# FFN silu taken unit by unit from f32, and the weight maximum finished in the last K pass

**Trace summary.** One profiled execution on the slowest core, in us unless ns is written; L12 is line 12 of the kernel. 1 busy time (PEld: TensorE's weight loads), 2 busy tenths in 40 slices (PEclk: granted clock), 3 DMA queues, 4 the chain that ended last, 5 costly groups with the idle time before them and its releaser, 6 DMA issues.

```text
span 864.0 us, 11026 instructions; the slowest of 8 cores (860.4 to 864.0 us)
## 1 busy us (share of the span) xinstructions
PE 811.1 (94%) x4034; PEld 384.9 (45%) x4115; DVE 420.3 (49%) x495; ACT 234.7 (27%) x296; POOL 38.6 (4%) x73
## 2 busy tenths in 40 slices
PE   0489999999999999999999999999998999999997
PEld 0244544454444444444444444444443444444443
DVE  3551353021591366445574537462847877444443
ACT  3482545122211121111211111211143444480000
POOL 1001100000100000000000000000010000300000
PEclk9999999999999999999999999999999999999999
DMA  8858997060330651813716436002048452999541
GB/s 207 236 99 175 236 234 136 1 97 1 53 58 1 94 154 58 173 72 87 163 67 132 112 110 110 1 7 91 2 123 202 163 195 97 172 249 232 186 162 74
DMA packets 26068, 104.13 MB, mean 121 GB/s; under 512 B 2464, under 2 KB 6688, under 8 KB 19872
## 3 DMA queue, kind: packets, MB, share of 16 engines
q0 software_dynamic: 13056, 33.56, 25.5%
q1 hardware_dynamic: 12960, 69.86, 24.4%
HBM read 128.57 MB, written 8.39 MB: 159 GB/s over the span
## 4 chain that ended last, share of the span: by engine, by line
PE 87%; DMA 4%; DVE 3%; ACT 3%; issue 2%; another core or an unknown queue 0%; DVEq 0%; ACTq 0%; SPq 0%; POOLq 0%
PE pm L762 25%; PE pm L781 25%; PE pm L872 13%; PE pm L697 9%; PE pm L793 9%; PE kvp L733 2%; DMA xf<-x 2%; ACT xn L347 1%; PE kvp L793 1%; PE pt L680 1%; DMA WQ<-wq 1%; DMA m_cst<-consts 1%; DVE m_bst L464 1%; PE pt L718 1%; DVE m_dd L492 1%
## 5 line engine op out<-in xcount | busy, mean ns | idle before, releaser
L781 PE MATMUL pm<-WV,XT 128*128 128x512 bf16 x1000 | 228.2, 379 | 1.3
L762 PE MATMUL pm<-WK,XT 128*128 128x512 bf16 x1004 | 222.4, 379 | 1.1
L762 PEld LDWEIGHTS pm<-WK,XT 128*128 128x128 bf16 x1024 | 100.0, 98 | 119.9
L781 PEld LDWEIGHTS pm<-WV,XT 128*128 128x128 bf16 x1024 | 98.3, 98 | 110.5
L697 PE MATMUL pm<-XT,WQ 128*128 128x512 bf16 x498 | 113.4, 383 | 4.5 <-DVE XT L478 3.2
L492 DVE RECIPROCAL m_dd<-m_dd 128x512 f32<-128x512 f32 x32 | 107.3, 3352 | 3.3
L414 ACT ACTIVATE KS<-m_Kt,m_decf 128x512 bf16<-128x512 f32 x64 | 46.0, 721 | 194.9 <-DVE m_Kt L587 194.9
L872 PE MATMUL pm<-QO,XT 128*128 128x512 bf16 x438 | 96.5, 379 | 0.5
L587 DVE TENSOR_TENSOR m_Kt<-pm,m_bkB 128x512 f32<-128x512 f32 x64 | 43.8, 688 | 100.4 <-PE pm L762 99.7
L421 ACT CAST m_Vx<-pm 128x512 bf16<-128x512 f32 x64 | 37.7, 589 | 189.2 <-PE pm L781 185.8
L697 PEld LDWEIGHTS pm<-XT,WQ 128*128 128x128 bf16 x512 | 49.9, 99 | 62.8 <-issue 6.8
(11 more groups left out here) (89 smaller groups left out, 479.1 us busy)
## 6 DMA issues: line engine op xcount, KB each, us to landing
xf<-x SPq DMA_DIRECT2D x16, 1024.0 KB, 11.2
WM<-ws SPq DMA_DIRECT2D x16, 1024.0 KB, 5.7
WS<-ws SPq DMA_DIRECT2D x16, 1024.0 KB, 5.0
WQ<-wq POOLq DMA_DIRECT2D x16, 512.0 KB, 16.2
WK<-wk POOLq DMA_DIRECT2D x16, 512.0 KB, 16.5
WV<-wv POOLq DMA_DIRECT2D x16, 512.0 KB, 13.0
xres<-xT SPq DMA_DIRECT2D x16, 512.0 KB, 10.2
yT<-outF SPq DMA_DIRECT2D x16, 512.0 KB, 3.3
```

The lines of the kernel that those rows point to most:

```text
L762: m = E.matmul(out=pm[u % 4][:, :], lhsT=XT[:, kc * SEQ + tc * 128:kc * SEQ + (tc + 1) * 128], rhs=WK[:, kc * 512:(kc + 1) * 512], start=( ...
L781: m = E.matmul(out=pm[u % 4][:, :], lhsT=XT[:, kc * SEQ + tc * 128:kc * SEQ + (tc + 1) * 128], rhs=WV[:, kc * 512:(kc + 1) * 512], start=( ...
```

**Old kernel.**

| | before |
|---|---|
| median of 3 runs | 865.82 us (865.42 to 866.42) |
| profiled execution, its time | 865.51 us |
| span of the slowest core (core 0) / of all cores | 864.0 us / 860.4 to 864.0 us |
| granted TensorE clock of the cores | 0.997 to 1.000 |
| TensorE matmul busy | 811.1 us (94%) |
| VectorE busy | 420.3 us (49%) |
| ScalarE busy | 234.7 us (27%) |
| chain that ended last | PE 87%, DMA 4%, DVE 3%, ACT 3% |

**Computes.**

```python
xn = _layernorm(x)                                   # x: (4, 2048, 2048)
Q, K, V = relu(proj(Wq)), relu(proj(Wk)), proj(Wv)   # 16 heads of 128
KV, Ksum = einsum('bhnd,bhne->bhde', K*decay, V), (K*decay).sum(2)
s = (Q KV / (Q Ksum + 1e-6)) @ Wo.T + bo
scale = max(abs(weight))
f = (layernorm(xn) @ sign(weight).T) * scale * gamma + beta
x_out = x + s * silu(f)
```

**Change tried.** Silu is no longer a loop of 32 operations behind the blocks. VectorE writes each finished sum in f32 back into the buffer that held the intermediate sum (`E1`, `E2`, `E5`), and ScalarE takes silu from there, or for the fourth unit from PSUM, into `gT` (bf16, the room of `gRaw`), inside the loop of the blocks. The copies into these buffers in the next block now wait for silu, not for the addition. The four operations that finish the maximum stand behind groups 3 and 4 of the last K pass and use bank `pt[1]` of the attention instead of `kvp`, with `gsc` ready before the blocks begin.

```diff
@@ -81,7 +81,7 @@
         WV = at("WV", (128, KC * 512), BF16, R3_O)
         WQ = [at(f"WQ{i}", (128, D), BF16, R3_O + 4096 * i) for i in range(4)]
         KS = at("KS", (128, TT * 512), BF16, R3_O + 16384)
-        gRaw = at("gRaw", (128, KC * TOWN), BF16, R3_O)
+        gT = at("gT", (128, KC * TOWN), BF16, R3_O)
         SG = [at(f"SG{i}", (128, D), BF16, SG_O + 4096 * i) for i in range(2)]
         WM = at("WM", (128, D), F32, SG_O)
         R12B = at("R12B", (128, TOWN), F32, SG_O)
@@ -201,6 +201,10 @@
             return ("v_ev" if ps % 2 else "k_add"), TT * (ps // 2) + tc + 1
 
         O_BANK = (0, 2, 3, 1)
+
+        def gate_done(n):
+
+            return ("g11", "g12", "g21", "g22")[n % 4], n // 4 + 1
 
         def max_after(dt, tc):
 
@@ -375,10 +379,19 @@
                 E.sign(out=sign_tile(b % 2, 0), in_=WS[0][:, :].rearrange("p (k c) -> p k c", c=1024)
                        ).then_inc(sem["sg1"], 1)
 
+            def gate(n, src, name):
+
+                do = n // 2
+                E.activation(out=gT[:, n * 512:(n + 1) * 512], in_=src, func=AF.Silu, scale=gsc[:, do:do + 1],
+                             bias=cst[:, C_BET + do:C_BET + do + 1]).then_inc(sem[name], 1)
+
             def c21(b):
                 E.wait_ge(sem["f4"], b + 1)
-                n = 2 * (2 * b + 1)
-                E.copy(out=gRaw[:, n * 512:(n + 1) * 512], in_=pm[b % 2][:, :]).then_inc(sem["c21"], 1)
+                gate(4 * b + 2, pm[b % 2][:, :], "g21")
+
+            def c22(b):
+                E.wait_ge(sem["c22"], b + 1)
+                gate(4 * b + 3, Ebuf["E5"][:, :], "g22")
 
             E.wait_ge(sem["c_in"], 16)
             E.activation(out=decf[:, :], in_=cst[:, C_POS:C_POS + TT], func=AF.Exp,
@@ -425,14 +438,17 @@
                         sign2(0)
                     if dt == NDT - 1 and tc == 13:
                         sign1(0)
+            E.wait_ge(sem["mc"], 5)
             for b in range(NB):
                 E.wait_ge(sem["f1"], b + 1)
                 if b:
-                    E.wait_ge(sem["c11"], b)
+                    E.wait_ge(sem["g11"], b)
                 E.copy(out=Ebuf["E1"][:, :], in_=pm[b % 2][:, :]).then_inc(sem["e1"], 1)
+                if b:
+                    c22(b - 1)
                 E.wait_ge(sem["f5"], b + 1)
                 if b:
-                    E.wait_ge(sem["c22"], b)
+                    E.wait_ge(sem["g22"], b)
                 E.copy(out=Ebuf["E5"][:, :], in_=pm[2 + b % 2][:, :]).then_inc(sem["e5"], 1)
                 if b:
                     c21(b - 1)
@@ -440,21 +456,16 @@
                     sign2(b + 1)
                 E.wait_ge(sem["f6"], b + 1)
                 if b:
-                    E.wait_ge(sem["c12"], b)
+                    E.wait_ge(sem["g12"], b)
                 E.copy(out=Ebuf["E2"][:, :], in_=pm[b % 2][:, :]).then_inc(sem["e2"], 1)
                 if b + 1 < NB:
                     sign1(b + 1)
+                E.wait_ge(sem["c11"], b + 1)
+                gate(4 * b, Ebuf["E1"][:, :], "g11")
+                E.wait_ge(sem["c12"], b + 1)
+                gate(4 * b + 1, Ebuf["E2"][:, :], "g12")
+            c22(NB - 1)
             c21(NB - 1)
-            E.wait_ge(sem["mc"], 5)
-            E.wait_ge(sem["c11"], NB)
-            E.wait_ge(sem["c12"], NB)
-            E.wait_ge(sem["c22"], NB)
-            E.wait_ge(sem["c21"], NB)
-            for n in range(NU):
-                do = n // 2
-                g = gRaw[:, n * 512:(n + 1) * 512]
-                E.activation(out=g, in_=g, func=AF.Silu, scale=gsc[:, do:do + 1],
-                             bias=cst[:, C_BET + do:C_BET + do + 1]).then_inc(sem["silu"], 1)
 
 
         def vec_prog(E):
@@ -546,9 +557,8 @@
                 minus_or_plus(s_sum(par, 3), a_half(par, 0, 1), s_sum(par, 1), ALU.subtract, "ss")
                 minus_or_plus(s_sum(par, 2), a_half(par, 0, 0), a_half(par, 1, 0), ALU.subtract, "ss")
 
-            def c_out(b, name, bank, e, n):
-                E.tensor_tensor(out=gRaw[:, n * 512:(n + 1) * 512], in0=bank, in1=Ebuf[e][:, :],
-                                op=ALU.add).then_inc(sem[name], 1)
+            def c_out(name, bank, e):
+                E.tensor_tensor(out=Ebuf[e][:, :], in0=bank, in1=Ebuf[e][:, :], op=ALU.add).then_inc(sem[name], 1)
 
             stats(0)
             scales(0)
@@ -592,6 +602,17 @@
                     i = max_after(dt, tc)
                     if i is not None:
                         absmax(i)
+                    if dt == NDT - 1 and tc == 3:
+                        E.wait_ge(sem["mc_mm"], 1)
+                        E.tensor_copy(out=s11r[0:1, 0:128], in_=pt[1][0:1, 0:128]).then_inc(sem["mc"], 1)
+                        E.wait_ge(sem["mc"], 2)
+                        E.reduce_max(out=s11r[0:1, 128:129], in_=s11r[0:1, 0:128], axis=AX.X).then_inc(sem["mc"], 1)
+                    if dt == NDT - 1 and tc == 4:
+                        E.wait_ge(sem["mc_mm"], 2)
+                        E.tensor_copy(out=s11c[:, :], in_=pt[1][:, 128:129]).then_inc(sem["mc"], 1)
+                        E.wait_ge(sem["mc"], 4)
+                        E.tensor_scalar(out=gsc[:, :], in0=cst[:, C_GAM:C_GAM + KC], scalar1=s11c[:, :],
+                                        scalar2=None, op0=ALU.mult).then_inc(sem["mc"], 1)
                     if n == 2:
                         for j in range(2):
                             E.wait_ge(sem["r12_mm"], j + 1)
@@ -632,36 +653,27 @@
                 pair(8 * (NDT - 1) + b)
                 E.wait_ge(sem["f2"], b + 1)
                 E.wait_ge(sem["e1"], b + 1)
-                c_out(b, "c11", yb, "E1", 4 * b)
-                if b == 0:
-                    E.wait_ge(sem["mc_mm"], 1)
-                    E.tensor_copy(out=s11r[0:1, 0:128], in_=kvp[0:1, 512:640]).then_inc(sem["mc"], 1)
-                    E.wait_ge(sem["mc"], 2)
-                    E.reduce_max(out=s11r[0:1, 128:129], in_=s11r[0:1, 0:128], axis=AX.X).then_inc(sem["mc"], 1)
+                c_out("c11", yb, "E1")
                 if b + 1 < NB:
                     s_first(b + 1)
                 E.wait_ge(sem["f3"], b + 1)
                 E.wait_ge(sem["e2"], b + 1)
-                c_out(b, "c12", pm[2 + b % 2][:, :], "E2", 4 * b + 1)
-                if b == 0:
-                    E.wait_ge(sem["mc_mm"], 2)
-                    E.tensor_copy(out=s11c[:, :], in_=kvp[:, 1000:1001]).then_inc(sem["mc"], 1)
-                    E.wait_ge(sem["mc"], 4)
-                    E.tensor_scalar(out=gsc[:, :], in0=cst[:, C_GAM:C_GAM + KC], scalar1=s11c[:, :], scalar2=None,
-                                    op0=ALU.mult).then_inc(sem["mc"], 1)
+                c_out("c12", pm[2 + b % 2][:, :], "E2")
                 if b + 1 < NB:
                     s_rest(b + 1)
                 E.wait_ge(sem["f7"], b + 1)
-                c_out(b, "c22", pm[b % 2][:, :], "E5", 4 * b + 3)
+                E.wait_ge(sem["e5"], b + 1)
+                c_out("c22", pm[b % 2][:, :], "E5")
             for n in range(NU):
                 do, tt = n // 2, n % 2
                 o = outF[do % 3][:, tt * 512:(tt + 1) * 512]
                 E.wait_ge(sem["o_mm"], n + 1)
-                E.wait_ge(sem["silu"], n + 1)
+                name, cnt = gate_done(n)
+                E.wait_ge(sem[name], cnt)
                 if do >= 3:
                     E.wait_ge(sem[f"y{do % 3}_out"], 16 * (do // 3))
                 E.scalar_tensor_tensor(out=o, in0=pm[O_BANK[n % 4]][:, :], scalar=cst[:, C_BO + do:C_BO + do + 1],
-                                       in1=gRaw[:, n * 512:(n + 1) * 512], op0=ALU.add,
+                                       in1=gT[:, n * 512:(n + 1) * 512], op0=ALU.add,
                                        op1=ALU.mult).then_inc(sem["y_a"], 1)
                 E.wait_ge(sem[f"xr{do % 4}_in"], 16 * (do // 4 + 1))
                 E.wait_ge(sem["y_a"], n + 1)
@@ -765,6 +777,17 @@
                     a = pair_after(dt, 0, tc)
                     if a is not None:
                         pair(a)
+                    if dt == NDT - 1 and tc == 3:
+                        E.wait_ge(sem["mc"], 1)
+                        E.wait_ge(sem["at_dd"], 8 * (dt - 1) + 1)
+                        E.transpose(out=pt[1][0:1, 0:128], in_=maxg[:, KC:KC + 1], identity=idf
+                                    ).then_inc(sem["mc_mm"], 1)
+                    if dt == NDT - 1 and tc == 4:
+                        E.wait_ge(sem["mc"], 3)
+                        E.matmul(out=pt[1][:, 128:129], lhsT=ones[:, :], rhs=s11r[0:1, 128:129], start=True,
+                                 stop=True).then_inc(sem["mc_mm"], 1)
+                    if dt == NDT - 1 and tc == 5:
+                        E.wait_ge(sem["mc"], 4)
                     if dt == 0 and tc == 1:
                         E.wait_ge(sem["r12"], 3)
                         for t in range(8):
@@ -808,7 +831,7 @@
                 if b < 2:
                     E.wait_ge(sem["v_ev"], TT * NDT - 3 + b)
```

(18 more changed lines are left out.)

**Estimate beforehand.** TensorE was taken to set the pace in the FFN blocks, about 12.6 us per full block. Removing 4.4 us (wait and clock) and adding about 0.6 us of new wait gave -3.8 us: 862.0 us, range 860.2 to 864.8.

**Effect.** New time over old: 0.9959, so close to no change.

The changed kernel took 862.86 us against 866.32 us for the kernel before in the same comparison: a ratio of 0.9959, 95% interval [0.9949, 0.9970], or 3.55 us less (2.6 to 4.4). In the profiled execution the span went from 864.0 us (core 0) to 860.5 us (core 7), and the mean over the eight cores from 862.2 to 859.4 us.

The account below looks back on a forecast made before the run.

Parts of the forecast that it names:

- The wait of 2.7 us goes: In block 0, TensorE's 2.7 us standstill until VectorE, held by an attention division, has reduced the maximum was expected to go.
- The clock comes back, 1.7 us: Behind that idle time the granted clock falls to 0.97 and 0.69 in two 5 us stretches; the 1.7 us lost goes.
- The small steps cost as much in the K pass as in block 0: The small matmuls of the maximum cost as much in the K pass as in block 0, so nothing was counted.
- A new wait of 0.6 us for `c22`: TensorE, ready for block 0's fourth product near 657.1, waits about 0.6 us for VectorE's `c22` sum, reached near 657.6.
- Silu moved out of the tail saves nothing, and inside a block disturbs nothing: Moving 32 silus (22.7 us) saves nothing; inside a block ScalarE reaches about 9 us of 12.6, copies still in time.
- The way to slower, two table loads a block costing 1 us each: If silu and sign share no table, two 1.28 us loads a block make copies late: 870 us; chance of slower 0.08.

**Why the prediction was right.**

The forecast was 862.0 us, in a range of 860.2 to 864.8, from a sum of -3.8 us; measured were 862.86 us and -3.55 us (2.6 to 4.4). The main cause of the gain is that the weight's maximum is no longer made final beside block 0, where TensorE stood still 2.7 us for it and lost clock behind that: with the maximum moved alone the kernel had a ratio of 0.9962 to the kernel before, with silu moved alone 0.9998, and with both 0.9959.

**The wait of 2.7 us goes: right.** In block 0 VectorE came to the maximum only behind an attention division of 3.35 us. In the last K pass the same steps stand between groups of 16 matmuls, and TensorE waited for none of them. From ScalarE's first copy in block 0 to that in block 2, cores whose clock had not fallen needed 26.69 us before and 24.0 to 24.1 us after, with core 7 at 24.82 us.

**The clock comes back, 1.7 us: right, and the runs agree with counting it nearly in full, because the metric is the slowest core.** After the standstill three of eight cores had run at a granted clock of 0.69 to 0.83 in a stretch of 5 us, losing 1.5 to 1.7 us, and one of these three was the slowest. In that execution the fall cost the metric less than its 1.7 us: core 7, without a fall, had a span of 862.8 us against the 864.0 us of core 0, so 1.2 us at most. With 12 useless matmuls put into the wait, so that the path was as long but TensorE was busy, all cores stayed at 1.00 in the stretches behind it, and the kernel took 864.83 us against 866.79 us, ratio 0.9979 [0.9968, 0.9989], or 1.8 us (1.0 to 2.8): about half of the gain without shortening anything. The Trainium skill (TensorE: Matmul & The Clock Gate, Part 1: The HAM clock gate) says that a gate with two ratios, half and full, follows how busy the engine has been. The runs agree: with silu moved alone, and so with the wait in place, one core was granted 0.50 through a whole stretch of 5 us, the lower level of 1.2 GHz; with the wait filled, none fell below 1.00.

**The small steps cost as much in the K pass as in block 0: right.** By the starts of the matmuls behind them, the transpose had taken 0.11 us and the broadcast 0.33 us of block 0, together 0.44 us, and they put 0.52 us into the K pass (from 16.95 to 17.47 us, from the first to the sixth group of K on core 0).

**A new wait of 0.6 us for `c22`, VectorE's last sum of a block: right.** TensorE's product that needs the sum starts 0.60 us later than the steps of its matmuls would let it; the profile shows 0.45 us of that as idle time, since a record ends 0.16 us behind its last step. The size is in part luck. The two times that the forecast worked out, 657.1 and 657.6 us, are 0.5 us apart. It took VectorE's six operations at their length of 0.68 us, but they start 0.60 to 0.66 us apart, so the sum was ready about 0.3 us sooner; TensorE was ready about 0.3 us sooner too, and started 0.15 us after the sum.

**The terms added up.** By the steps TensorE had stood still 2.88 us (2.72 us of idle time, and the 0.16 us by which the record ahead outlasts its step). So the change took 2.88 + 0.44 - 0.60 = 2.72 us out of the blocks of core 0, as 26.69 us (a core without the fall of the clock) against 23.97 us shows, and put 0.52 us into the K pass. With the 1.69 us of the clock that is 3.9 us less on this core, beside 3.8 us in the forecast and 3.55 us measured for the slowest core.

**Silu moved out of the tail saves nothing, and inside a block disturbs nothing: right.** From the last copy of the blocks to the end core 0 needed 121.57 us before and 121.62 us after. With silu moved alone, cores at full clock needed 26.69 us from block 0 to block 2, as before, and the ratio was 0.9998 [0.9988, 1.0008].

**A term that the forecast left out: the signs.** With the wait gone block 2 begins 2.7 us or more sooner after block 0, where nothing else holds it, and on some cores the weight for its signs comes later than it is wanted. On core 7 it took 12.5 us to land, where the median load of this weight took 5.9 us; `Wo` was loaded beside it, but no run tried whether that is the reason. TensorE waited 0.7 us for the signs on core 7, which became the slowest at 860.5 us; the next core was at 860.3 us, so it cost that execution 0.2 us. The wait also showed, 0.2 to 0.5 us on five cores, with the maximum moved alone.

**The way to slower, two table loads a block costing 1 us each: did not come, and was priced too high.** The forecast gave this way 870 us, as the less likely case. Sign, copy and silu ran from one table: there is one load in the whole stage. Where an exp in each of seven blocks forced two loads a block, 14 in all, the kernel took 863.75 us, ratio 0.9970 [0.9958, 0.9981], some 0.9 us more than the changed kernel and not clear of noise: the two copies had had 0.9 to 1.4 us of idle time ahead of them and became no wait of TensorE. What fails in this price is that it turned ScalarE's added work straight into waits of TensorE; what counts is the idle time ahead of each copy that TensorE needs. The Trainium skill (ScalarE: Activation LUTs, What ACT_TABLE_LOAD costs) puts a switch at 1283 ns for the load and about as much again for a drain. The trace of the kernel with the forced loads has the 1.28 us, but no such drain: a load began 0.01 us after the silu ahead of it had ended, and the exp 0.01 us after the load.

It was not tried whether another order on VectorE would remove the wait for `c22`, or an earlier load of the weight the wait for signs.

**What to carry to other kernels.**

A serial chain across engines (transpose, copy, reduction, broadcast) belongs where every link has a group of independent matmuls to hide behind, not beside a stage that starts on fresh dependencies. Price a standstill of TensorE as its length plus what the clock loses behind it, per core, and take the slowest core. Before work is put on an engine that is half busy, read the idle time just ahead of the instructions that the critical engine needs, and look at what begins earlier once a wait is gone: the loads that it needs may not come earlier with it.

**What the runs showed of the hardware.**

- The same 2.7 us of standstill brought the clock down on three of eight cores in one execution of the kernel before and on five of eight in the kernel with silu moved alone, with a loss of 1.5 to 3.1 us on these cores and none on the others. A wait of the same length on every core thus gave an unequal loss.
- Twelve extra matmuls of 512 columns in the wait did not lengthen the path and saved about 1.8 us of 866 (1.0 to 2.8).
- A table load on ScalarE took 1.28 us with 0.01 us to either side; two in each of seven blocks cost about 0.9 us of 863 us, not clear of noise, because most of them fell into idle time.
